# A two-layer graph network: more gathered rows picked from on-chip columns in layer 2, the gathered rows added by TensorE, and no square root in its node stage

### What does this kernel compute?

```python
def layer_0(feat, weight, src, dst, etypes):              # 16 relations
    h_src = feat[src]
    msg = 0
    for r in range(16):
        msg = msg + (h_src * (etypes == r)[:, None]) @ weight[r]
    return segment_sum(msg, dst)

def layer_1(node, edge, W1m, b1m, W2m, b2m, W1u, b1u, W2u, b2u, src, dst):
    h = silu(concat([edge, node[src], node[dst]]) @ W1m + b1m)
    mean = segment_mean(h @ W2m + b2m, dst)
    hu = silu(concat([node, mean]) @ W1u + b1u)
    return hu @ W2u + b2u

x = layernorm(x + layer_0(x, ...))
x = layernorm(x + layer_1(x, edge_attr, ...))
```

### What was edited?

In layer 2, 4 tiles of each chunk instead of 3 are picked as columns (68 per group by ScalarE, 60 by VectorE; a group has 8 tiles, and the picks for a chunk are spread over its 4 groups). The gathered rows are no longer added by VectorE: TensorE adds them to the same PSUM bank with one more matmul against the identity, and ScalarE takes Silu straight from PSUM. The inverse deviation of layer 2's layer norm is computed by VectorE alone, from a start value made with integer operations and three Newton steps. The node stage is spread over more steps, with two buffers for its output. The indices of each group are loaded by SyncE from DRAM into the 4 slots, in both layers, in place of the copy by VectorE; stores of layer 1's tables come at a later step of SyncE's loop. The fallback branch, which these inputs don't take, is changed to match and not shown.

```diff
...
+ROOT_BITS = 0x5F3759DF
+BY_1, BY_2 = 3, 4
 BY_ENGINE = max(BY_1, BY_2)
 ACT_1, DVE_1 = 68, 28
-ACT_2, DVE_2 = 56, 40
+ACT_2, DVE_2 = 68, 60
...
-        src_i = sb("src_i", [P, (NG + U) * T], I32)
...
-        fin = apart_1[:, 512:512 + 2 * D].rearrange("p (b f) -> p b f", b=2)
-        hu_t = apart_1[0:D1, 640:640 + 2 * P]
+        fin = apart_1[:, 512:512 + 4 * D].rearrange("p (s b f) -> p s b f", s=2, b=2)
+        hu_t = apart_1[0:D1, 768:768 + 2 * P]
...
+        NEWTON = 3
+        N_ROOT = 3 + 3 * NEWTON
...
-        TR, PRE, SEG, ADD, NODE = 1, 2, 3, 4, 10
-        STORE = 16
+        TR, PRE, SEG, ADD, NODE = 1, 2, 3, 4, 11
+        STORE_PQ, STORE = 15, 19
...
-            sp.dma_start(src_i[:, 0:U * T], src_tab[:, 0:U * T]).then_inc(s_src0, 16)
+            sp.dma_start(idx[:, :, :].rearrange("p u t -> p (u t)"), src_tab[:, 0:U * T]).then_inc(s_src0, 16)
...
-            sp.dma_start(src_i[:, U * T:NT], src_tab[:, U * T:NT]).then_inc(s_src, 16)
...
+            def load_idx(t, sem_):
+                sp.dma_start(idx[:, t.slot, :], src_tab[:, bass.ds(t.n * T, T)]).then_inc(sem_[t.slot], 16)
...
-                def chunk_step(at):
-                    if t := at(0):
+                def rel_step(at):
+                    if (t := at(0)) and not (isinstance(t.n, int) and t.n < U):
+                        wait_from(sp, r_two, t, U)
+                        sp.sem_inc(sp_turns, 1)
+                        load_idx(t, r_idx)
+                    if t := chunk_of(at(U)):
                         if not isinstance(t.n, int) or 0 < t.n <= LOADS_1 - U:
                             sp.wait_ge(r_by_act, t.n)
                             sp.wait_ge(r_by_dve, t.n)
                             sp.sem_inc(sp_turns, 1)
-                            load_rows(0, t.n + U, t.slot, r_rows)
+                            load_rows(0, t.n + U, t.place % U, r_rows)
+                    if t := chunk_of(at(STORE_PQ)):
+                        if isinstance(t.n, int) and t.n == NC - 1:
+                            sp.wait_ge(r_two, NG)
+                            for n in range(U):
+                                load_idx(Turn(n, 0, n, n, 0), e_idx)
                         store_pq(t)
-                pipeline(sp, NC, 0, chunk_step)
+                pipeline(sp, NG, STORE_PQ, rel_step, unroll=LAP)
...
                     if t := at(0):
                         wait_from(sp, e_pre, t, U)
+                        if not (isinstance(t.n, int) and t.n < U):
+                            sp.sem_inc(sp_turns, 1)
+                            load_idx(t, e_idx)
                         load_edges(e_ea[t.slot], t.slot, t.n)
...
-            def gather_step(idx_sem, gat_sems, table, its_tiles, first):
+            def gather_step(idx_sems, gat_sems, table, its_tiles, first):
...
-                        pool.wait_ge(idx_sem, t.n + (1 - first))
+                        pool.wait_ge(idx_sems[t.slot], (t.round + (1 - first // U)) * 16)
...
-            def deviation(t, first, stride, ready, ss_sem, std_sem, used):
+            def squares(t, first, stride, ready, ss_sem):
                 act.wait_ge(ready, t.n + 1)
                 for b in range(2):
                     if b or not isinstance(t.n, int) or t.n:
                         act.wait_ge(ss_sem, t.n * 2 + b)
                     act.activation(sq[:, :], nodes[:, first + b * stride:first + b * stride + D],
                                    ACT.Square, accum_out=ss[:, b:b + 1]).then_inc(ss_sem, 1)
-                act.wait_ge(ss_sem, (t.n + 1) * 2)
-                wait_from(act, used, t, 1, N_RSTD)
-                act.activation(std[:, :], ss[:, :], ACT.Sqrt, bias=eps[:, 0:1], scale=1.0 / D)\
-                    .then_inc(std_sem, 1)
 
             def deviation_1(t):
-                deviation(t, 2 * D, 4 * D, m_mm, m_ss, m_std, m_rstd)
-
-            def node_b(t):
+                squares(t, 2 * D, 4 * D, m_mm, m_ss)
+                act.wait_ge(m_ss, (t.n + 1) * 2)
+                wait_from(act, m_rstd, t, 1, N_RSTD)
+                act.activation(std[:, :], ss[:, :], ACT.Sqrt, bias=eps[:, 0:1], scale=1.0 / D).then_inc(m_std, 1)
+
+            def node_hidden(t):
                 act.wait_ge(f_pre, 2 * (t.n + 1))
                 wait_from(act, f_tr, t, 1)
                 act.activation(hu[:, :, 0:D], pre_u[:, :, :], ACT.Silu).then_inc(f_hu, 1)
+
+            def node_turned(t):
                 act.wait_ge(f_tr, t.n + 1)
                 wait_from(act, f_z, t, 1)
                 act.activation(hu_t[:, :], nodes[0:D1, 0:2 * P], ACT.Copy).then_inc(f_hut, 1)
-                deviation(t, 2 * P, D, f_z, f_ss, f_std, f_rstd)
+
+            def squares_2(t):
+                squares(t, 2 * P, D, f_z, f_ss)
...
+                    if t := chunk_of(at(NODE + 2)):
+                        node_hidden(t)
...
                     if t := at(PRE):
-                        act.wait_ge(e_sum, t.n + 1)
-                        act.activation(r[:, t.slot, 0:tiles(t), 0:D], r[:, t.slot, 0:tiles(t), 0:D],
-                                       ACT.Silu).then_inc(e_h, 1)
+                        act.wait_ge(e_pre, t.n + 1)
+                        wait_from(act, e_seg, t, U)
+                        act.activation(r[:, t.slot, 0:tiles(t), 0:D], pre[t.slot % 2][:, 0:tiles(t) * D]
+                                       .rearrange("p (t f) -> p t f", f=D), ACT.Silu).then_inc(e_h, 1)
...
-                    if t := chunk_of(at(NODE + 1)):
-                        node_b(t)
-                pipeline(act, NG, NODE + 1, edge_step, unroll=LAP)
+                    if t := chunk_of(at(NODE + 2)):
+                        node_turned(t)
+                    if t := chunk_of(at(NODE + 3)):
+                        squares_2(t)
+                pipeline(act, NG, NODE + 3, edge_step, unroll=LAP)
...
-            def put_idx(n, slot, sem_):
-                dve.tensor_copy(idx[:, slot, :], src_i[:, bass.ds(n * T, T)]).then_inc(sem_, 1)
...
+            def inverse_deviation_2(t):
+                bits, done = rstd[:, :].bitcast(I32), t.n * N_ROOT
+                dve.wait_ge(f_ss, (t.n + 1) * 2)
+                wait_from(dve, f_fin, t, 1)
+                dve.tensor_scalar(var[:, :], ss[:, :], 1.0 / D, EPS, ALU.mult, ALU.add).then_inc(f_rstd, 1)
+                dve.wait_ge(f_rstd, done + 1)
+                dve.tensor_scalar(bits, var[:, :].bitcast(I32), 1, None, ALU.arith_shift_right).then_inc(f_rstd, 1)
+                dve.wait_ge(f_rstd, done + 2)
+                dve.tensor_scalar(bits, bits, -1.0, float(ROOT_BITS), ALU.mult, ALU.add).then_inc(f_rstd, 1)
+                for k in range(NEWTON):
+                    dve.wait_ge(f_rstd, done + (3 * k + 3))
+                    dve.scalar_tensor_tensor(step[:, :], rstd[:, :], -0.5, rstd[:, :], ALU.mult, ALU.mult)\
+                        .then_inc(f_rstd, 1)
+                    dve.wait_ge(f_rstd, done + (3 * k + 4))
+                    dve.tensor_tensor(step[:, :], step[:, :], var[:, :], ALU.mult).then_inc(f_rstd, 1)
+                    dve.wait_ge(f_rstd, done + (3 * k + 5))
+                    dve.scalar_tensor_tensor(rstd[:, :], step[:, :], 1.5, rstd[:, :], ALU.add, ALU.mult)\
+                        .then_inc(f_rstd, 1)
+                dve.wait_ge(f_rstd, done + N_ROOT)
...
-                        dve.wait_ge(r_two, t.n + 1)
-                        put_idx(t.n + U, t.slot, r_idx)
...
-            def node_c(t):
-                inverse_deviation(t, f_std, f_rstd, f_fin)
-                if not (isinstance(t.n, int) and t.n == 0):
-                    dve.wait_ge(f_out, t.n * 16)
-                dve.tensor_tensor(fin[:, :, :], by_block(nodes[:, 2 * P:2 * P + 2 * D]),
+            def node_c(t, stored):
+                inverse_deviation_2(t)
+                if not (isinstance(stored, int) and stored == 0):
+                    dve.wait_ge(f_out[t.place % 2], stored * 16)
+                dve.tensor_tensor(fin[:, t.place % 2, :, :], by_block(nodes[:, 2 * P:2 * P + 2 * D]),
...
-                    if t := at(PRE):
-                        dve.wait_ge(e_pre, t.n + 1)
-                        dve.wait_ge(e_gat[t.slot], gathered_2(t))
-                        wait_from(dve, e_seg, t, U)
-                        n, more = by_pool_2(t), BY_2 if by_engine_2(t) else 0
-                        ps = pre[t.slot % 2][:, :].rearrange("p (t f) -> p t f", t=T)
-                        if more:
-                            dve.tensor_copy(r[:, t.slot, n:n + more, 0:D], ps[:, n:n + more, :])
-                        dve.tensor_tensor(r[:, t.slot, 0:n, 0:D], ps[:, 0:n, :], gat[:, t.slot, 0:n, 0:D],
-                                          ALU.add).then_inc(e_sum, 1)
-                        dve.wait_ge(e_sum, t.n + 1)
-                        put_idx(t.n + U, t.slot, e_idx)
...
+                    if t := chunk_of(at(NODE + 1)):
                         node_a(t)
-                    if t := chunk_of(at(NODE + 2)):
-                        node_c(t)
```

(116 more changed lines are left out.)

3 lines of the change are left out of this document (removed).

### What did one profiled run look like?

The page is one execution under the profiler, slowest core; times in us unless marked ns, Lnnn a source line. Parts: engine busy times, 40 slices in busy tenths (PEclk is TensorE's granted clock), DMA queues, the critical chain, the costliest instruction groups (busy, mean ns, idle before and its releaser), DMA issues.

```text
span 3621.5 us, 90359 instructions
## 1 busy us (share of the span) xinstructions
PE 2371.7 (65%) x11637; PEld 1729.0 (48%) x11638; DVE 2303.6 (64%) x16118; ACT 2923.9 (81%) x25112; POOL 2690.9 (74%) x2855
## 2 busy tenths in 40 slices
PE   3776666666667666766756666666666676666665
PEld 2554444444445444544444545544455454445454
DVE  7777777777777777777555555555555555555552
ACT  5988888888888888888478888888888888888884
POOL 7777777777777777777667777777777777777775
PEclk8666666676766666667666666666666666666666
DMA  4111111111111111111122222222222222222221
GB/s 100 31 31 32 30 32 31 32 31 32 30 32 30 32 31 32 31 32 30 27 66 62 62 63 62 62 61 64 61 61 64 62 63 62 60 64 61 60 65 37
DMA packets 213057, 172.87 MB, mean 48 GB/s; under 512 B 141116, under 2 KB 141376, under 8 KB 212432
## 3 DMA queue, kind: packets, MB, share of 16 engines
q0 software_dynamic: 90912, 93.28, 13.5%
q1 hardware_dynamic: 121440, 74.02, 8.0%
q10 hardware_dynamic: 144, 0.80, 0.1%
HBM read 158.00 MB, written 9.79 MB: 46 GB/s over the span
## 4 chain that ended last, share of the span: by engine, by line
POOL 67%; issue 25%; DVE 2%; ACT 2%; PE 1%; SPq 1%; DMA 1%; POOLq 1%; DVEq 0%; ACTq 0%
POOL gat L545 67%; ACT apart L680 1%; SPq L421 1%; DVE picked L933 1%; DMA gat<-p_tab,idx 0%; DVEq L373 0%; DVE apart L1059 0%; DVE apart L865 0%; DVE agg L964 0%; PE bank L1149 0%; DMA row_tab<-onehot 0%; DVE agg L1082 0%; POOLq L558 0%; POOLq L61 0%; PE bank L1255 0%
## 5 line engine op out<-in xcount | busy, mean ns | idle before, releaser
L545 POOL DMA_INDIRECT gat<-p_tab,idx x1419 | 1339.0, 944 | 464.7 <-issue 429.0
L545 POOL DMA_INDIRECT gat<-x_rows,idx x1390 | 1311.5, 944 | 429.7 <-issue 422.1
L636 ACT ACTIVATE picked<-columns 64x4 uint8 x13056 | 1303.4, 190 | 159.4 <-issue 153.6
L680 ACT ACTIVATE apart<-columns 64x4 uint8 x10752 | 1057.6, 186 | 72.5 <-issue 68.9
L1059 DVE TENSOR_TENSOR apart<-columns,bank 64x4 uint8<-64x4 uint8 x7680 | 644.9, 191 | 261.3 <-issue 260.0
L1214 PE MATMUL bank<-onehot,apart 128*128 128x128 f32 x3126 | 647.5, 371 | 0.0
L1214 PEld LDWEIGHTS bank<-onehot,apart 128*128 128x128 f32 x3126 | 553.1, 266 | 132.1 <-issue 132.1
L1149 PE MATMUL bank<-agg,w_st 128*64 128x256 f32 x784 | 284.8, 543 | 344.7 <-DVE agg L964 344.7
L964 DVE TENSOR_TENSOR agg<-bank,agg 128x512 f32 x392 | 271.3, 692 | 314.3 <-PE bank L1214 214.2
L933 DVE TENSOR_TENSOR picked<-columns,bank 64x4 uint8<-64x4 uint8 x5376 | 401.3, 144 | 33.7 <-issue 16.6
L1149 PEld LDWEIGHTS bank<-agg,w_st 128*64 128x64 f32 x784 | 150.9, 200 | 464.0 <-DVE agg L964 353.6
(11 more groups left out here) (142 smaller groups left out, 2176.9 us busy)
## 6 DMA issues: line engine op xcount, KB each, us to landing
agg<-edge_t SPq DMA_DIRECT2D x196, 256.0 KB
agg<-q_tab SPq DMA_DIRECT2D x1568, 4.0 KB
gat<-p_tab,idx POOLq DMA_INDIRECT x1419
gat<-x_rows,idx POOLq DMA_INDIRECT x1390, 2.5
p_tab<-p_st SPq DMA_DIRECT2D x49, 64.0 KB
q_tab<-q_st SPq DMA_DIRECT2D x49, 64.0 KB
columns<-x_t SPq DMA_DIRECT2D x1, 3125.0 KB, 28.9
new_x<-apart SPq DMA_DIRECT2D x48, 64.0 KB
```

The costliest lines, as they stand in the source:

```text
L545: pool.indirect_dma_start(to, None, table, bass.IndirectOffsetOnAxis(ap=index, axis=0))\
L636: ins = act.activation(as_bytes(picked_1[:, t.place // U % 2, e:e + 1]), columns[0:D, bass.ds(at_, 4)], ACT.Copy)
L680: ins = act.activation(as_bytes(picked_2[D:P, t.place // U % 2, e:e + 1]), columns[D:P, bass.ds(at_, 4)], ACT.Copy)
```

### What were the times without the change?

| what | value |
|---|---|
| median of three runs | 3624.96 us |
| the profiled execution | 3623.26 us, span 3621.5 us |
| GpSimd busy | 2690.9 us (74%) |
| ScalarE busy | 2923.9 us (81%) |
| VectorE busy | 2303.6 us (64%) |
| TensorE matmul busy | 2371.7 us (65%), granted clock 0.662 over the span |
| chain that ended last | GpSimd gathers 67%, "issue" 25% |

### What was predicted before the run?

GpSimd's gathers were taken to bound layer 2: 48 fewer save 60 us, giving 3565 us. With VectorE or ScalarE eating half, 49 chunks times 0.7 us save 34 us, giving 3592 us, between 3560 and 3650 us 8 times in 10.

### What happened to the run time?

Faster: a run takes 1.3% less time than it did.

The changed kernel takes 3573.64 us in the median of four runs (3572.49 to 3579.26), the kernel before beside it 3623.49 us: a ratio of 0.9866, 95% interval 0.9849 to 0.9883. That is 49.9 us less. The forecast was 3592 us, between 3560 and 3650 us. The profiled execution of the changed kernel is the slowest of its four, 3579.26 us, with a span of 3577.4 us; that of before had 3621.5 us, so the two traces differ by 44.1 us.

The account below looks back on a forecast made before the run.

Parts of the forecast that it names:

- GpSimd's gathers are the limit, and 48 fewer of them are the gain: Layer 2: gathers at 1.248 us apiece set the pace; 28 per chunk instead of 29 save 60 us, giving 3565 us.
- VectorE or ScalarE eat half of that gain: Layer 2: a chunk takes about 35.5 us instead of GpSimd's 34.9, so 34 us are gained over 49 chunks.
- The term that was mis-sized is VectorE's: VectorE's work and issue per layer 2 chunk, put at 34.7 to 36.3 us, at or just above GpSimd's 34.9.
- The chain of small dependent operations: VectorE's longer Newton chain in layer 2, estimated to add about 2.5 us per chunk, from 0.17 us per small operation.
- the upper price of a pick: VectorE in layer 2: a pick costs 0.118 us with its issue, so 80 more cost up to 9.4 us.
- ScalarE at 33.8 us per chunk: ScalarE in layer 2: about 32 us busy per chunk, 33.8 us with the issue of its picks.
- Layer 1 and the loads of indices cost nothing: Layer 1 keeps its gathers, and SyncE's loads of indices have three groups of slack.

### Why was the forecast right, and where its sum was off?

**GpSimd's gathers are the limit, and 48 fewer of them are the gain: right.** This is the main cause. Each gather takes 1.2485 us of GpSimd (0.944 us busy, 0.30 us of issue), 29 per chunk before and 28 after, so 59.9 us less over the kernel. With the fourth tile taken away again and everything else of the change kept, the kernel took 3629.55 us, 55.9 us more than the changed kernel's 3573.64 us, and 6.4 us more than the kernel before, which took 3623.19 us beside it. In the changed kernel GpSimd issued 1120 gathers in 1400 us with no wait for indices.

**The prediction let VectorE or ScalarE eat half of that gain, 35.5 us per chunk instead of 34.9: wrong.** A chunk takes 35.0 us, which is what 28 gathers take, so nothing of the gain was eaten in the steady part. The term that was mis-sized is VectorE's, put at 34.7 to 36.3 us. Its own parts (20.7 busy, 7 of issue, 8 to 9.4 for picks, less 4.2, and 2.5 for the chain) add up to 34.0 to 35.4 us only. With the adds of the gathered rows given back to VectorE, its busy time rose by 1.9 us per chunk (25.4 to 27.3 us) and a chunk took 35.3 us, 3587.20 us in all; so in the changed kernel VectorE needs at most about 33.4 us (35.3 less 1.9). Two parts were too large. The chain of small dependent operations was estimated at 2.5 us more per chunk; by the traces it went from 0.86 to 2.37 us, 1.5 us more. And the upper price of a pick counted every gap before it as work: VectorE's gaps before picks were 0.034 us per pick before and are 0.028 us after, so part of them was slack.

**ScalarE at 33.8 us per chunk, just under GpSimd: right.** It is busy 31.9 us. With the square root put back on it, the kernel took 3638.49 us at 36.2 us per chunk, of which ScalarE was busy 34.3 us; it waited for no other engine there. Two table loads of 1.283 us and a Sqrt of 0.296 us less leave 33.3 us for the changed kernel. So the square root was worth 65 us here, more than the fourth tile itself, because it is what keeps ScalarE below GpSimd. The Trainium skill, "ScalarE activation tables: per-element evaluation and per-set limits", section "What a function is on this engine", says that two functions in different sets are one table load of 1283 ns apart; the trace agrees: with the square root back there are two table loads per chunk, one before the Sqrt and one before the next Silu, each of 1283 ns in the mean.

**The spreading of the node stage had no term in the sum: the largest thing that was missed.** The prediction counted busy time and issue and no waits inside a step, though in the trace before ScalarE already waited 4.1 us per chunk for other engines, beside 30.2 us of work and 1.6 us of issue, in a chunk of 36.2 us. With the node stage back in its old steps the kernel took 3726.15 us, 152.5 us more than with it spread, at the same 31.9 us of ScalarE's work per chunk but 6.6 us of idle time instead of 3.1 us. Square waits for TensorE 1.8 us per chunk there (65.1 us over 36.4 chunks), the copy of the turned rows 0.7 us, the one-hot's copy 0.9 us. With only the number of picked tiles raised and nothing else of the change, the kernel took 3857.60 us: ScalarE's 34.7 us of work and 6.8 us of idle time made 41.5 us per chunk. In this the forecast was lucky: it came out right because the change has the spreading in it, not because its sum had checked that it was needed.

**Layer 1 and the loads of indices cost nothing: right.** Between 2000 and 3400 us no gather waits for a load of indices, in the changed kernel or with three tiles picked; in that stretch such waits come up only where another engine has fallen behind (139.1 us with the node stage in its old steps). Over the whole launch the changed kernel's gathers wait 8.2 us for such loads, 7.6 us of it at one place; the kernel before waited 10.9 us for VectorE's index copies, the change of layers left out.

**What was left out of the sum: the end.** A node stage that starts a step later and runs over more steps leaves three chunks instead of two behind the last gather, one after the other, and costs 9.5 us. Started one step earlier, the tail was 4.8 us shorter. 59.9 us less 9.5 us is 50.4 us, against 49.9 us measured; the start of layer 2 moves by a few microseconds from kernel to kernel (1821.2 to 1828.6 us) and was not taken apart.

The two misses have opposite signs and partly cancel, which is luck too. The forecast took 34 us of the 60 us, so it was 26 us too careful in the steady part, and 9.5 us too hopeful at the end. That is 16.5 of the 18.4 us between the forecast of 3592 us and the 3573.64 us measured.

### What carries over to other kernels?

When one engine works without waiting for others, count its instructions: the gain is their number times their pitch, as long as every other engine stays below it. For an engine that comes close, add to its busy time the waits that stand between its own instructions within a step; moving the links of a dependent chain to different steps removed them here without removing any work. And a deeper pipeline is paid for at its end, so count the chunks left behind the last of the bounding instructions.

### What did the runs show of the hardware?

Silu over 128x512 read from PSUM took 597 ns, read from SBUF 629 ns. Indirect gathers of 128 rows, one after the other, started 1.248 us apart with VectorE busy 51% of the stretch (three tiles picked) and 72% (the node stage one step earlier) alike. The changed kernel shows 1.251 us in its slowest execution. It loads its indices by 388 DMAs of 4 KB, but the two kernels at 1.248 us have the same loads, so the loads alone are not the cause; what is stays open.
